# Choosing the buffer slot of each load in the first sweep of a graph kernel by how long it has been free

## The edit

The key by which `slots1` picks among the usable slots has as its first part, as before, the load at which the slot is free by the estimate, or the present load if that is past. The second part, which decides between slots that are free already, was the slot's number; now it is the load at which the slot came free. The number of slots, the order of the loads, adds and products, and the rules by which a load waits for its slot's former block stay as they are.

```diff
             usable = range(RING if i >= READS1 - RING else SLOTS if busy_to < LOW_SLOTS_UNTIL - 1 else 8)
-            slot = min(usable, key=lambda x: (max(free_at[x], i), x))
+            slot = min(usable, key=lambda x: (max(free_at[x], i), free_at[x]))
             free_at[slot] = {"later": i + 3, "known": i + 5, "kept": (q + 1) * QUADS + KEPT_AT + 5}[kind]
```

## What the kernel has to compute

```python
# x: (8192, 128), adj: (8192, 8192), all float32
h = jnp.maximum(_layernorm(x, axis=-1), 0.0)

def _lap_mul(A, x):
    d = 1.0 / jnp.sqrt(jnp.sum(A, axis=-1))
    return d[:, None] * (A @ (d[:, None] * x))
z = _lap_mul(A, h) @ W1 + b1
z = jax.nn.leaky_relu(z, negative_slope=0.1)
sq = jnp.sum(z * z, axis=-1)
d2 = jnp.maximum(sq[:, None] + sq[None, :] - 2.0 * (z @ z.T), 0.0)
S = jnp.exp(-jnp.sqrt(d2 + 1e-10) / 2.0)
S = jnp.where(ranks < 4, S, 0.0)       # the four nearest rows of each row
out = _lap_mul(S + A, h) @ W2 + b2
return x + out
```

## Where the time went without the edit

| | before |
|---|---|
| median of 3 runs | 2954.79 us (2951.08 to 2956.77) |
| profiled execution, its own time | 2960.62 us |
| its span | 2958.7 us |
| mean granted TensorE clock | 0.961 |
| busy: PE, DVE, ACT, POOL | 90%, 77%, 44%, 37% of the span |
| first load used by VectorE, last add of the first sweep | 20.0 us, about 819 us |
| adds of the first sweep (L928, L932) | 2.29 us each, 240 in all |

### Its profile

The page is one execution under the profiler, slowest core; times in us unless marked ns, Lnnn a source line. Parts: engine busy times, 40 slices in busy tenths (PEclk is TensorE's granted clock), DMA queues, the critical chain, the costliest instruction groups (busy, mean ns, idle before and its releaser), DMA issues. The chain is left out here.

```text
span 2958.7 us, 26036 instructions
## 1 busy us (share of the span) xinstructions
PE 2670.2 (90%) x9906; PEld 1671.5 (56%) x9906; DVE 2278.3 (77%) x1116; ACT 1312.4 (44%) x1545; POOL 1096.0 (37%) x677
## 2 busy tenths in 40 slices
PE   2365778999999998888999999999999999899997
PEld 1232333444477776555677777777777777644443
DVE  7887777778899999699887897877978879722233
ACT  1120000000067777445666666766666666512121
POOL 0000000000000000000666666776666666667773
PEclk8687889999999999999999999999999999999999
DMA  9878988889988886100445544555554545699993
GB/s 342 327 284 341 364 347 348 342 316 373 358 331 340 329 314 257 42 0 8 159 169 171 167 148 158 175 165 170 174 160 149 179 156 161 233 346 396 396 389 139
DMA packets 154156, 719.07 MB, mean 243 GB/s; under 512 B 16561, under 2 KB 55730, under 8 KB 74674
## 3 DMA queue, kind: packets, MB, share of 16 engines
q1 hardware_dynamic: 99314, 659.73, 59.1%
q0 software_dynamic: 17408, 33.57, 5.0%
q10 hardware_dynamic: 37312, 24.12, 2.7%
HBM read 683.80 MB, written 33.55 MB: 242 GB/s over the span
## 5 line engine op out<-in xcount | busy, mean ns | idle before, releaser
L579 POOL TENSOR_TENSOR ring_lo<-ring,a_hi 128x1024 fp32r<-128x1024 f32 x320 | 769.2, 2435 | 604.6 <-ACT a_hi L779 604.6
L803 ACT ACTIVATE row<-psum,nsq_col 128x1536 f32<-128x1536 f32 (+1 forms) x384 | 536.6, 1400 | 474.2 <-PE psum L1246 438.3
L1067 DVE MAX8 v_all<-row 128x8 f32<-128x8192 f32 x64 | 556.2, 8691 | 204.9 <-ACT row L803 204.9
L1072 DVE FIND_INDEX8 i_all<-v_all,row 128x8 uint32<-128x8192 f32 x64 | 555.8, 8685 | 0.0
L1239 PE MATMUL psum<-z_hi 128*128 128x512 f32 x1024 | 428.0, 418 | 27.2 <-ACT row L803 25.3
L560 POOL TENSOR_TENSOR diag<-ident,deg 128x512 f32<-128x512 f32 x16 | 27.0, 1685 | 1134.6 <-PE psum L1218 1049.4
L1240 PE MATMUL psum<-z_lo,z_hi 128*128 128x512 f32 x1024 | 404.9, 395 | 0.0
L1156 PE MATMUL psum<-ring,hw 128*128 128x512 f32 x656 | 304.1, 621 | 53.1 <-DVE hw L908 52.4
L932 DVE TENSOR_TENSOR acc<-acc,ring 128x2048 f32<-128x2048 f32 x117 | 268.8, 2297 | 82.8 <-DMA ring<-at_blocks 79.6
L779 ACT ACTIVATE a_hi<-ring 128x1024 fp32r<-128x1024 f32 x320 | 319.8, 1048 | 6.8 <-PE psum L1271 6.4
L1243 PE MATMUL psum<-z_hi,z_lo 128*128 128x512 f32 x1024 | 298.1, 393 | 0.0
(11 more groups left out here) (131 smaller groups left out, 3196.1 us busy)
## 6 DMA issues: line engine op xcount, KB each, us to landing
ring<-at_blocks SPq DMA_DIRECT2D x431, 1024.0 KB, 5.1
kept_low<-at_blocks SPq DMA_DIRECT2D x96, 1024.0 KB, 7.3
ring_more<-at_blocks SPq DMA_DIRECT2D x64, 1024.0 KB, 20.7
kept_high<-at_blocks SPq DMA_DIRECT2D x29, 1024.0 KB, 8.4
partials<-part_out POOLq DMA_DIRECT2D x64, 256.0 KB, 4.7
hw_table<-hw_out ACTq DMA_DIRECT2D x4, 1024.0 KB, 9.6
partials<-part_out SPq DMA_DIRECT2D x16, 256.0 KB, 5.5
gat<-x ACTq DMA_DIRECT2D x16, 256.0 KB, 29.1
```

The lines of the kernel that those rows point to most:

```text
L579: nc.gpsimd.tensor_tensor(ring_lo[:, k % RING, here], block[:, here], high3(k, hf).bitcast(f32), ALU.subtract).then_inc(pool_lo_made, 1)
L803: nc.scalar.activation(rows[t % 2][:, start * SLAB:(start + size) * SLAB], bank(GROUP_BANKS * (n % 2), size), ACT.Identity, scale=2.0, bia ...
L1067: nc.vector.max(v_all[:, t, :], rows[t % 2][:, :]).then_inc(max_found, 1)
L1072: nc.vector.max_index(i_all[:, t, :], v_all[:, t, :], rows[t % 2][:, :]).then_inc(row_free, 1)
```

## Expected

The prediction took load slots, not engines, to bound the first sweep up to about 500 us, and PE after that. Winning 20 of 44 us DMA idle time, passed to the end, gave 2955 - 20 = 2935 us, range 2912 to 2952.

## Timing with the edit

The kernel needs nearly the same time, 0.32% less.

| | before | after |
|---|---|---|
| median of 18 runs each | 2955.48 us (2948.34 to 2959.66) | 2944.64 us (2940.60 to 2954.13) |
| ratio, 95% interval | | 0.9968 (0.9958 to 0.9977) |
| profiled execution, its own time and span | 2960.62, 2958.7 us | 2941.63, 2939.7 us |
| last fold of the first sweep (L945) | 819.5 us | 796.5 us |
| first product of the second sweep (L1190) | 823.8 us | 805.9 us |

The kernel became 9.5 us faster (0.0032 x 2955.5), a little under half of the 20 us that were forecast. The two profiled executions lie further apart, by 19.0 us: that of before is above all its 18 timed runs and that of after near the lowest of its own.

The account below looks back on a forecast made before the run.

Parts of the forecast that it names:

- The sign of the forecast: Whole kernel: faster, with chances 0.78 for faster by over 0.2%, 0.14 within 0.2%, 0.08 slower by over 0.2%.
- the stretch that it had ruled out: First sweep from about 500 us: PE nears saturation, so nothing more is won there, though an earlier start is kept.
- the stretch on which it had counted: First sweep from 100 to 500 us: loads go out earlier, winning 20 us of 44 us of DMA idle time.
- What bounds the early sweep: First sweep up to about 500 us: no engine saturated; slots hold loads back, queue waiting 304.9 us for products, 266.5 for adds.
- The size of the early term: First sweep, 100 to 500 us: 20 us won, a little under half of 44 us DMA idle time below 0.98.
- Nothing is added: First sweep: the same 256 loads, adds and products run in the same order, so the change adds no work.
- From 500 us PE gives nothing more: First sweep from about 500 us: PE nears saturation, 99.88 of 100 us busy from 700 to 800, so no further gain.
- The strongest way to a slower result: First sweep: longest-idle slots go to blocks multiplied late, loads stall once more for 17.47 us, giving 2972 us; slower by over 0.2%: 0.08.

## Afterwards

### Why the forecast had the right sign and twice the size

The kernel became 9.5 us faster (ratio 0.9968, 0.9958 to 0.9977). The main cause is the late half of the first sweep, whose blocks come in sixteen slabs of sixteen: with the new rule in slabs 9 to 15 alone the kernel took 0.9967 of the time before, 9.8 us less. There TensorE, busy for 167.85 of the 180 us from 480 to 660 us, is busy for 178.75 after the change (179.44 with the late half alone). The sign of the forecast came out right by luck: the gain came from the stretch that it had ruled out, and the stretch on which it had counted lost time.

- **What bounds the early sweep, right.** The forecast said that slots, not engines, hold the loads back up to 500 us. The new rule in slabs 0 to 8, with the squares of the layer norm moved out of the buffer that is being stored, gave 7.4 us. Without that move it lost 6.5 us.
- **The size of the early term, the step that failed.** The forecast took 20 us out of 44 us of DMA idle time between 100 and 500 us. The new rule in slabs 0 to 8 alone made the kernel 6.5 us slower, and 7.4 us faster with the squares moved. That idle time was no measure of the gain: by the same reckoning it is 50 us after (shares of 0.74, 0.85, 0.89 and 0.94), and the end of the adds of slab 7, at 430 us, came 1.5 us earlier.
- **"Nothing is added", wrong.** Loads, adds and products stayed, but the deeper block queue shares the DMA engines with a 1 MB store that ScalarE waits for. The store's landing went from 19.9 to 37.6 us, ScalarE waited 26.23 us, VectorE 13.56 us behind it, and slab 1 took 14.8 us longer. With the squares in a buffer of their own the kernel with the new rule took 0.9906 of the time before, 18 us less than with the rule alone; the same move under the lowest-number rule changed nothing (1.0004).
- **"From 500 us PE gives nothing more", wrong.** That was read from 700 to 800 us, where TensorE was busy for 99.88 of 100 us. From 480 to 660 us it had 12 us of idle time, most of it at the row sums of each slab: 1.32, 3.78 and 3.01 us at 530, 582 and 632 us. The Trainium skill, "Perfetto Trace Analysis", section "Optimization Strategy", reads the same gap coming again on the engine that should be saturated as a sign that buffers may be short. The gaps are there, but no buffer was missing: the lowest-number rule left one of ten slots unused through slab 10 and another, one of eight, from the middle of slab 11 on, and with that rule kept and only its estimates of when a slot comes free made longer, in the same buffers, the gaps nearly closed (177.54 of 180 us busy).
- **Why the lowest number costs time.** A first answer, that it turns over too few slots, fell: with a slot called free two loads later from slab 9 on, so that seven were turned over in slabs 13 to 15 in place of five, the time was 0.9992 (0.9981 to 1.0004). In each of slabs 10 to 12 one load stood in the queue for 13.7 to 17.2 us behind the product of a kept block (one that stays in its buffer until a later slab), which TensorE, running behind, had yet to make. With the slots of kept blocks called free four loads later as well, the lowest-number rule took 0.9964 (0.9949 to 0.9980). What goes with the gain in every run is how long VectorE waits for blocks ahead of the adds of slabs 9 to 12: 45.3 us before and 40.2 with the first, longer estimate, against 31.5 with both, 24.7 with the new rule and 22.8 with its late half. So the late gain is that loads stand less behind products just ahead, so that VectorE closes a slab in time for TensorE's row sums; it is not that no load stands long, as one of 13.7 us stayed in the run with both estimates. The longer estimate for kept blocks was not run by itself, so how much each adds is not shown.
- **The strongest way to a slower result was one more stall behind a late product, as long as the 17.47 us near 213 us. It came in part, and was made good.** In slab 2 the load queue stood for 17.3 us behind a product and VectorE for 12.17 us behind it, and the slab took 61.0 us in place of 51.4, with the squares moved 60.4. The old stall, in slab 3, shrank from 17.47 to 8.65 us, and that slab went from 69.7 to 59.7. What slowed the kernel on balance was a store, which the forecast had not named.

Left open: the timed parts do not add up. Late half alone (-9.8) and early half with the squares moved (-7.4) make -17 us, the two together -27.8, which rests on four runs; the early half as it is and the late one make -3.3 against -9.5. The differences, 10.6 and 6.2 us, are more than the intervals allow (about 7 and 5 us, an estimate from the 95% intervals of each taken as independent). In the traces, one execution each, the parts nearly add up at the first score product: 14.0 us earlier with the late half, 11.2 with the early half and the squares moved, 26.1 with both. Where the rest of the difference lies is not shown.

### What to carry to other kernels

When buffers are assigned ahead of time by an estimate, an estimate that is too short can put the whole in-order queue behind a product that is not made yet; taking the buffer free longest (here 9.8 us), or a longer estimate for every kind of block (10.6 us), avoids it. Before a load queue is made deeper, look for small stores and loads on the other queues and who waits for them: here that wait ate 14 to 18 us, and moving 8 KB a partition to another place gave them back. Idle time of the DMA engines says little of what running further ahead will give (here 44 us were idle, and running ahead in the early half gave 7.4 with the squares moved). Read saturation in the stretch where the change acts, not in the one next to it, and ask of each gap at a stage's end which buffer held the last load.

### What the runs showed of the hardware

The time of a 1 MB store from ScalarE's queue, in packets of 0.5 KB, depends on how long the block queue beside it, in packets of 8 KB, stays filled: 19.9 us with the lowest-number rule, 37.6 with the new one, and 50.6 with the new one and no wait behind it that lets the block queue run dry. A part of each is time behind the rest of `x` on the same queue (2, 13 and 13 us); the store's own packets took 17.4, 24.0 and 36.5 us, while 659, 1075 and 1744 packets of blocks went out beside its 2048. With both queues filled, from 65 to 85 us of the kernel after, they sent 1085 and 1092 packets. The median of the four stores was 9.6 us before and 5.7 us after.
